# Projection matmuls between attention steps: four strips of 32 weight columns in place of two of 64

## The diff under test

Each step of the projection inside the attention has four matmuls with 32 weight columns, which write partitions 0 to 31, 32 to 63, 64 to 95 and 96 to 127 of the bank, where it had two with 64 columns. The inputs, the 512 positions streamed by each matmul, the order of the steps and the semaphore after the eighth step are as before. The projections of the first pair of heads, ahead of the attention, keep one matmul of 128 columns.

```diff
@@ -711,8 +711,8 @@
                 if kc == 0:
                     proj_first(p)
                     sy.wait_ge(s_me, means[0])
-                proj_mm(c, w, nb, PJ, kc, 0, 64)
-                ins = proj_mm(c, w, nb, PJ, kc, 64, 128)
+                for a in range(0, 128, 32):
+                    ins = proj_mm(c, w, nb, PJ, kc, a, a + 32)
                 if kc == 7:
                     ins.then_inc(s_pj, 1)
```

## The program it belongs to

```python
# x: (8, 2048, 1024), w_qkv: (1024, 3072), 16 heads of 64
q, k, v = jnp.split(x @ w_qkv, 3, axis=-1)
q, k, v = (to_heads(q), to_heads(k), to_heads(v))
q = _apply_rope(q, cos, sin)
k = _apply_rope(k, cos, sin)
scores = jnp.einsum('bhqd,bhkd->bhqk', q, k) * scale
scores = jnp.where(causal, scores, jnp.finfo(scores.dtype).min)
attn = jax.nn.softmax(scores, axis=-1)
out = jnp.einsum('bhqk,bhkd->bhqd', attn, v)
x = _layernorm(x + merge_heads(out) @ w_out)
gate = silu(_bitlinear(x, w_gate)); up = _bitlinear(x, w_up)
x = _layernorm(x + _bitlinear(gate * up, w_down))
```

## Baseline

| what | value |
|---|---|
| time, median of 3 runs | 1206.29 us (1205.73 to 1206.93) |
| profiled execution | 1203.49 us; span of its slowest core 1201.9 us (cores 1190.9 to 1201.9) |
| TensorE matmul busy | 1119.8 us, 93% of the span, 8816 matmuls |
| VectorE busy | 706.6 us, 59% |
| ScalarE busy | 603.4 us, 50% |
| GpSimd busy | 119.4 us, 10% |
| mean granted TensorE clock of the cores | 0.987 to 0.993 |
| projection matmuls in strips of 64 | 896, between 75 and 416 us: 123.8 us busy |

### Its profile

How to read it: one execution, slowest core, us unless ns; L and a number is a source line. 1 busy time by engine, 2 the same in 40 slices (tenths; PEclk the granted TensorE clock), 3 DMA queues, 4 the chain that set the end, 5 groups by cost and what they waited for, 6 DMA issues and landing times.

```text
span 1201.9 us, 22438 instructions; the slowest of 8 cores (1190.9 to 1201.9 us)
## 1 busy us (share of the span) xinstructions
PE 1119.8 (93%) x8816; PEld 512.6 (43%) x8838; DVE 706.6 (59%) x999; ACT 603.4 (50%) x815; POOL 119.4 (10%) x186
## 2 busy tenths in 40 slices
PE   3998998999888877999999999999999999999998
PEld 1443443444434433444444444444444444444443
DVE  2368787687777734688874544544544544543343
ACT  3336687888787887244443334334333333332400
POOL 2011134123231330000000000000000000000000
PEclk9999899999999999999999999999999999999999
DMA  9999989967999885567784453444443433332572
GB/s 280 314 330 330 273 284 336 321 232 227 308 312 304 255 296 159 186 187 213 221 200 111 97 123 97 97 123 97 99 121 97 102 92 97 77 99 71 119 145 78
DMA packets 152983, 225.56 MB, mean 188 GB/s; under 512 B 108144, under 2 KB 112368, under 8 KB 137520
## 3 DMA queue, kind: packets, MB, share of 16 engines
q1 hardware_dynamic: 149040, 214.28, 61.3%
q0 software_dynamic: 3840, 9.84, 2.8%
HBM read 148.19 MB, written 46.53 MB: 162 GB/s over the span
## 4 chain that ended last, share of the span: by engine, by line
PE 75%; DMA 9%; ACT 8%; POOL 4%; issue 2%; DVE 2%; SPq 0%; POOLq 0%; DVEq 0%
PE sc L775 37%; PE av L797 16%; ACT E L876 7%; PE pj L611 6%; PE pj L729 5%; PE av L704 4%; PE sc L657 4%; PE sc L797 2%; DMA ring<-wqk 2%; DMA ring<-wg 2%; DMA ring<-wv 2%; POOL E L1232 2%; POOL swp L1213 2%; PE su L704 2%; DMA ring<-wu 1%
## 5 line engine op out<-in xcount | busy, mean ns | idle before, releaser
L876 ACT ACTIVATE E<-sc 128x1024 bf16<-128x1024 f32 (+1 forms) x288 | 264.6, 979 | 50.8 <-PE sc L657 50.7
L899 ACT ACTIVATE sg<-sc,st 128x512 bf16<-128x512 f32 x128 | 87.8, 686 | 331.1 <-PE sc L775 331.0
L775 PE MATMUL sc<-TU,xqT 128*128 128x512 fp8e4 x1024 | 241.9, 379 | 0.0
L775 PE MATMUL sc<-TG,xqT 128*128 128x512 fp8e4 x1024 | 241.9, 379 | 0.0
L797 PE MATMUL av<-TD,hqT 128*128 128x512 fp8e4 x896 | 195.7, 379 | 0.0
L1121 DVE TENSOR_TENSOR h<-sc,sg 128x512 f32<-128x512 f32 x128 | 88.4, 691 | 162.5 <-PE sc L775 153.8
L611 PE MATMUL pj<-xT,wqk 128*64 128x512 bf16 (+1 forms) x928 | 133.0, 398 | 21.4 <-DVE xT L964 20.9
L775 PEld LDWEIGHTS sc<-TU,xqT 128*128 128x128 bf16 x1024 | 100.2, 98 | 120.8
L775 PEld LDWEIGHTS sc<-TG,xqT 128*128 128x128 bf16 x1024 | 100.2, 98 | 120.8
L797 PEld LDWEIGHTS av<-TD,hqT 128*128 128x128 bf16 x896 | 87.7, 98 | 105.7
L704 PE MATMUL av<-E,V 128*32 128x256 bf16 (+2 forms) x2432 | 100.0, 274 | 22.1 <-POOL E L1232 14.3
(11 more groups left out here) (88 smaller groups left out, 872.1 us busy)
## 6 DMA issues: line engine op xcount, KB each, us to landing
ring<-wg SPq DMA_DIRECT2D x28, 1024.0 KB, 17.0
ring<-wu SPq DMA_DIRECT2D x28, 1024.0 KB, 12.3
ring<-wd SPq DMA_DIRECT2D x16, 1024.0 KB, 11.7
dstg<-wd SPq DMA_DIRECT2D x16, 1024.0 KB, 6.6
hqs<-hq SPq DMA_DIRECT2D x64, 256.0 KB, 3.0
ring<-wqk SPq DMA_DIRECT2D x8, 1024.0 KB, 13.5
ring<-xu SPq DMA_DIRECT2D x8, 1024.0 KB, 25.5
swp<-QK POOLq DMA_DIRECT2D x64, 128.0 KB, 8.6
```

Source lines behind the costliest of these rows:

```text
L775: ins = e.matmul(bank[n % 2], xqT[t % 2][:, kc, :], W[:, n, kc * 512:(kc + 1) * 512], start=(kc == 0), stop=(kc == 7))
L876: on(e.activation(E[s % NE][:, :, a:z], SC[s % 2][:, :, a:z], AF.Exp, bias=-CSTAB, scale=0.125), s_sc, s + 1).then_inc(s_exp, 1)
L899: on(e.activation(sg[n % 2], G[n % 2], AF.Silu, scale=col(t, 19)), s_g, i + 1).then_inc(s_sg, 1)
```

## On the chip

The edit cost 0.76% of the run time.

The changed kernel takes 1213.26 us in the median of 4 runs (1212.40 to 1216.01), against 1206.32 for the kernel before in its 4 runs: 1.0076 times as long, 95% interval 1.0044 to 1.0108. It is slower, where 1199 us were forecast. The profiled execution took 1213.51 us.

What follows compares the result with a forecast made beforehand. TensorE was taken to set the pace in the attention, 55.23 of 60 us busy. About 117 iterations x 0.09 us save 10.5 us, two thirds kept as 7 us, from 1206.32 us to 1199 us, range 1194 to 1205.

Steps and rivals of the forecast that it cites:

- Four strips of 32 stream as fast as two of 64: Projections inside the attention: a set of four strips with 512 columns costs about 0.21 us, two of 64 the same.
- The switch of shape ahead of the projections goes: Eight row sums before projections take 0.32 us, should take 0.215; about 0.09 us saved per iteration, 10.5 us over 117.
- Issuing keeps up: 53 ns per strip are needed, 28 were shown: TensorE in the attention: 16 strips issued 28 ns apart, projections need 53 ns per strip, so issuing adds no time.
- The way to end slower: Small weight loads under 512-column projection streams don't overlap: 0.03 us more per set, 13 us over 448, 1209 us; slower 0.07.
- A third of the saving was to be lost to other engines: In attention iterations with projections, mask waits, exponentials and ScalarE at 84% limit the 10.5 us saving; two thirds, 7 us, kept.

## Looking back

### Why the prediction was wrong

The forecast was 1199 us, 7 us faster; the kernel took 1213.26 us, 7 us slower.

**The main cause: TensorE's instruction stream isn't fetched as fast as the changed kernel uses it.** Instructions come in pages of 256 (a packet of 16,384 bytes each), and the place where one page ends and the next begins is called a boundary here. In the changed kernel the packet of the next page starts a mean of 4.6 us after the engine has passed a boundary, lands 1.1 us later, and the engine goes on 1.4 us after that, 7.1 us in all. Before the change this took 7.5 us (the packet started after 4.9 us), a page held 8.48 us of work and other waits, and the gaps at boundaries came to 13.4 us per core. The change adds 1,792 instructions to the attention, so seven more pages, and it shortens their work to 6.88 us each: the gaps came to 32.9 us. That is 19.5 us lost against 14.0 us saved.

**That the cause is the fetch and not the strips** is shown by taking most of the other traffic away. With the background loads of the feed-forward weights cut to a quarter, instruction packets start a mean of 2.4 to 2.5 us after the boundary; the kernel with four strips took 1182.08 us and the one with two 1186.62 us. The same change is then 4.1 us faster (difference of the means, interval about 0.8 to 7.5), and with full loads it was 1% slower, some 12 us. Between those two pairs the gaps that the change adds fall from 20.9 to 4.3 us, and these 16.6 us are about the whole difference. The lighter loads also left less time at the lower clock, but that tells between the pairs for an estimated 2 us only. (All four of these kernels have plain copies in place of the transposing transfers, which alone change the time by nothing: ratio 1.0000.)

**Four strips of 32 stream as fast as two of 64: right.** The prediction took 0.21 to 0.215 us per step for both. The trace has 216 ns for each further step in both kernels.

**The switch of shape ahead of the projections goes: right, and worth more than said.** Eight row sums ahead of a projection run take 218 ns in the median where they took 322: 104 ns, and each run of projections ends 17 ns sooner before the scores. As an estimate for all of some 116 iterations that is 116 x 0.121 = 14.0 us, where 10.5 us were forecast. The Trainium skill, "TensorEngine Tiling (Array Packing)", section "Key Properties", says that a change of tiling mode drains the engine; this trace agrees in so far as the change of shape ahead of the projections costs about 0.1 us.

**"Issuing keeps up: 53 ns per strip are needed, 28 were shown": the step that failed.** On it the prediction put the cost of 1,792 more instructions at nothing; the runs showed 19.5 us more of gaps at boundaries. The step was right for a run of 16 matmuls, which took 28 ns each, and says nothing about a stream of some 10,000 instructions. A pace shown over half a microsecond lies within one page and tests no fetch. The traces that would have told the rest were at hand: 9.9 us of waits for "issue" in the stage of the change, 2% of "issue" in the chain of work that ended last, and an instruction queue of 73 packets for 18,700 TensorE instructions, 256 each. With the 8.9 us that a page lasted and fetches that were already late at some boundaries, a fifth more instructions in that stage, with less work in each page, were likely to cost something.

**The way to end slower was the wrong one.** The rival named was weight loads that don't overlap, 0.03 us a step. They overlap: a step takes 216 ns with two strips and with four. The cost was the fetch of the added instructions.

**A third of the saving was to be lost to other engines.** That was meant for waits on masks and exponentials. Counted from 75 us to the last projection, in the mean of the cores, the wait for masks hardly moved (up 0.5 us, to 10.3) and the one for exponentials rose from 4.9 to 9.3 us. With the background loads at a quarter, exponentials took 4.1 of 14.0 us back. That is near the third of the forecast, but it came from exponentials alone, and with the 4.3 us of gaps that the change added even there only 5.1 us were seen at the last projection.

**What stays open.** The sum up to the last projection nearly closes: 14.0 us saved, 19.5 us more of gaps, 4.4 more for exponentials and 0.5 for masks, 3.5 less for VectorE, and more time at the lower of the clock's two levels (1.2 and not 2.4 GHz: 20.5 us in place of 13.7 between 75 us and the last projection, of which, as an estimate, half the difference is lost, 3.4 us) make +10.3 us; 11.2 us are seen. Whether the added gaps brought the lower clock isn't shown. The profiled executions lie 10.0 us apart where the medians lie 6.9 us apart, with the kernel after spread over 1212.40 to 1216.01 us, so these terms describe the profiled pair and are larger than the measured difference. Why an instruction packet starts as late as it does is shown only so far as it depends on the other traffic.

Padding the two-strip kernel with some 1,400 instructions that do nothing, without slowing its matmuls, gave a page every 7.70 us, but only 16.4 us of gaps (7.29 us of work in a page) and about 3 us of time, hardly clear of noise. So the number of instructions alone isn't the cause; as far as these means tell, it takes the shorter work per page as well, and part of the difference lies in packets that started 0.36 us sooner in that run than with four strips on the same base, for a reason that no run here tells.

### What to carry to other kernels

Count a change's instructions as well as its busy time: divide the engine's work by pages of 256 instructions and hold the time of one against the delay of a fetch in the same stage, read from the packets of the instruction queue and from the waits for "issue". Where the two were close, here 6.88 against 7.1 us, splitting a matmul for a better shape bought nothing, and what was saved in the work came back as gaps; with light data traffic the same split paid, by 4.1 us. A wait for "issue" that tears a run of ready matmuls apart is the sign to look for.

### What the runs showed of the hardware that was not expected

- TensorE stands at a boundary of 256 instructions until about 1.4 us after the landing of a 16,384-byte packet that starts a mean of 4.2 to 4.9 us after the boundary before, in the six kernels with full loads (DMA engines some 90% busy from 95 us to the last projection), and 2.4 to 2.5 us after it with the background loads cut to a quarter (some 50% busy).
- A projection step for 128 outputs and 512 positions took 216 ns of TensorE, whether as four matmuls of 32 columns side by side or as two of 64.
- An instruction that does nothing isn't free on TensorE: 71 ns of the sequencer each where they follow one another, while a weight load and the matmul behind it were seen to start 2 ns apart.
